# A graph attention layer: the bias products of the edge stage one at a time among transposes and score products, and the scores in two PSUM banks

## What was changed

The bias products leave `edge_project`. Each is now issued alone: those of tile 1 and tile 2 after the second of four transposes in each half of a side, those of tile 3 and of the next group's tile 0 after the first and third tile of the score products. Each pair of heads now has its scores in a bank of its own, in the skip banks of tiles 0 and 1 behind their 264 columns, and ScalarE copies them out in two steps instead of one. The waits follow.

```diff
-        score_ps = vs_ps[:, 1, 0, HV:HV + R * H].rearrange("p (r h) -> p r h", h=H)
+        score_ps = [vs_ps[:, m, 1, HV:HV + 2 * R].rearrange("p (r h) -> p r h", h=2) for m in range(2)]
...
             def edge_running_max(g, j):
 
-                dve.wait_ge(e_score_copied, g + 1)
+                dve.wait_ge(e_score_copied, 2 * g + 2)
...
                 act.wait_ge(e_vs_ps_ready, R * g + r + 1)
-                if r == R - 1:
-                    act.wait_ge(e_score_ready, 2 * g + 2)
+                if r >= 2 and not e_fix(g, 0):
+                    act.wait_ge(e_score_ready, 2 * g + r - 1)
                 nc.scalar.copy(vs[:, j % 4, r, :, :], vs_ps[:, r % 2, :, 0:HV]).then_inc(e_vs_copied, 1)
 
-            def edge_scores(g, j):
+            def edge_scores(g, j, m):
 
                 if e_past(g, -2):
                     act.wait_ge(e_expo_ready, g - 1)
-                act.wait_ge(e_score_ready, 2 * g + 2)
-                nc.scalar.copy(seq[:, j % 2, :].rearrange("p (h t) -> p h t", t=R + 1)[:, :, 1:R + 1],
-                               score_ps.rearrange("p r h -> p h r")).then_inc(e_score_copied, 1)
+                nc.scalar.copy(seq[:, j % 2, :].rearrange("p (h t) -> p h t", t=R + 1)[:, 2 * m:2 * m + 2, 1:R + 1],
+                               score_ps[m].rearrange("p r h -> p h r")).then_inc(e_score_copied, 1)
...
                     edge_copy(i, j, 2)
+                    edge_scores(i, j, 0)
...
                     edge_copy(i, j, 3)
-                    edge_scores(i, j)
+                    edge_scores(i, j, 1)
...
-            def edge_transposes(g, j, side):
+            def edge_bias_rows(g, j, r, side):
+
+                t = R * g + r
+                if side == 0:
+                    if e_past(g, -1) or r >= 2:
+                        pe.wait_ge(e_vs_copied, t - 1)
+                    if r < 2 and e_past(g, -1):
+                        pe.wait_ge(e_score_copied, 2 * (g - 1) + r + 1)
+                at = (WB['v'], WB['s'])[side]
+                nc.tensor.matmul(vs_ps[:, r % 2, side, 0:HV], ones3[:, :], bias3[:, at:at + HV], start=True, stop=False)
+
+            def edge_transposes(g, j, side, bias=None):
...
                     for r in range(R):
                         last = nc.tensor.transpose(hT_ps[:, c, r * P:(r + 1) * P], xn[:, side, (C * r + c) * P:(C * r + c + 1) * P], ident[:, :])
+                        if bias is not None and r == 1:
+                            edge_bias_rows(bias[0], bias[1], bias[2], c)
                     last.then_inc(e_hTps_ready, 1)
...
             def edge_project(g, j, r):
 
-                t = R * g + r
-                if e_past(g, -1) or r >= 2:
-                    pe.wait_ge(e_vs_copied, t - 1)
-                if r == 1 and e_past(g, -1):
-                    pe.wait_ge(e_score_copied, g)
-                for side, at in ((0, WB['v']), (1, WB['s'])):
-                    nc.tensor.matmul(vs_ps[:, r % 2, side, 0:HV], ones3[:, :], bias3[:, at:at + HV], start=True, stop=False)
...
-            def edge_scores(g, j, m):
+            def edge_scores(g, j, m, bias=None):
 
                 pe.wait_ge(e_prod_ready, 2 * g + m + 1)
-                if m == 0:
-                    pe.wait_ge(e_vs_copied, R * g + 2)
                 for r in range(R):
-                    last = nc.tensor.matmul(score_ps[:, r, 2 * m:2 * m + 2], prodT[:, m, r * P:(r + 1) * P], head_sel[:, :], start=True, stop=True)
+                    last = nc.tensor.matmul(score_ps[m][:, r, :], prodT[:, m, r * P:(r + 1) * P], head_sel[:, :], start=True, stop=True)
+                    if bias is not None and r % 2 == 0:
+                        edge_bias_rows(bias[0], bias[1], bias[2], r // 2)
                 last.then_inc(e_score_ready, 1)
...
                 if e_live(i, 1):
-                    edge_transposes(i + 1, j + 1, 0)
+                    edge_transposes(i + 1, j + 1, 0, (i, j, 1))
...
                 if e_live(i, 1):
-                    edge_transposes(i + 1, j + 1, 1)
+                    edge_transposes(i + 1, j + 1, 1, (i, j, 2))
                 if edges:
                     edge_project(i, j, 2)
-                    edge_scores(i, j, 0)
+                    edge_scores(i, j, 0, (i, j, 3))
                     edge_project(i, j, 3)
-                    edge_scores(i, j, 1)
+                    edge_scores(i, j, 1, (i + 1, j + 1, 0))
 
             for side in range(2):
                 edge_transposes(0, 0, side)
+            for side in range(2):
+                edge_bias_rows(0, 0, 0, side)
```

## The computation

```python
h = relu(layernorm(x))
q, k, v = h @ Wq + bq, h @ Wk + bk, h @ Wv + bv      # 4 heads of 64
score = einsum('ehd,ehd->eh', q[src], k[dst]) / 8
a = exp(score - segment_max(score, dst)[dst])
rst = segment_sum(v[src] * (a / segment_sum(a, dst)[dst])[..., None], dst)
skip = h @ Wskip + bskip
gate = sigmoid(concat([skip, rst, skip - rst]) @ Wg + bg)
rst = gate * skip + (1 - gate) * rst
rst = layernorm(rst) * ln_scale + ln_bias
out = x + where(rst > 0, rst, prelu_alpha * rst)
```

## Baseline

| | us |
|---|---|
| median of 3 executions | 2234.18 (2233.61 to 2235.39) |
| profiled execution | 2230.95, its span 2229.3 |
| TensorE products busy | 2036.2 (91%) |
| VectorE busy | 2079.6 (93%) |
| ScalarE busy | 1801.8 (81%) |
| GpSimd busy | 1285.4 (58%) |
| mean granted TensorE clock | 0.979 |

### One profiled run, no edit

How to read it: one execution, slowest core, us unless ns; L and a number is a source line. 1 busy time by engine, 2 the same in 40 slices (tenths; PEclk the granted TensorE clock), 3 DMA queues, 4 the chain that set the end, 5 groups by cost and what they waited for, 6 DMA issues and landing times. The chain is left out here.

```text
span 2229.3 us, 41016 instructions
## 1 busy us (share of the span) xinstructions
PE 2036.2 (91%) x9837; PEld 1437.4 (64%) x9837; DVE 2079.6 (93%) x6479; ACT 1801.8 (81%) x4784; POOL 1285.4 (58%) x1364
## 2 busy tenths in 40 slices
PE   2999999999999999999996999999999999999980
PEld 1666666666666666666664666666666666666650
DVE  6899999999999999999996699999999999999985
ACT  2999999999999999999996566666766667676662
POOL 1344444444444444444676477777777777777733
PEclk9999999999999999999998999999999999999995
DMA  4599999999999999999998223333333333333320
GB/s 143 122 270 270 270 266 273 269 267 270 273 264 275 267 270 267 278 264 269 292 290 224 85 83 110 108 110 106 110 107 98 107 112 107 107 108 107 104 70 30
DMA packets 124713, 413.59 MB, mean 186 GB/s; under 512 B 22312, under 2 KB 23894, under 8 KB 124610
## 3 DMA queue, kind: packets, MB, share of 16 engines
q0 software_dynamic: 57072, 177.94, 37.8%
q1 hardware_dynamic: 67538, 234.61, 27.6%
HBM read 260.26 MB, written 155.87 MB: 187 GB/s over the span
## 5 line engine op out<-in xcount | busy, mean ns | idle before, releaser
L1271 PE MATMUL y_ps<-wd_sb,hTe 128*128 128x257 f32 x3136 | 788.0, 393 | 0.0
L1271 PEld LDWEIGHTS y_ps<-wd_sb,hTe 128*128 128x128 f32 x3136 | 564.7, 190 | 148.9 <-issue 83.9
L1059 ACT ACTIVATE xn<-xt,xbias,rsqrt 128x256 f32<-128x256 f32 x784 | 404.6, 587 | 26.4 <-DVE xbias L558 25.5
L418 POOL TENSOR_TENSOR rsqrt<-moments,guard 128x8 f32<-128x8 f32 (+1 forms) x200 | 39.4, 197 | 605.6 <-DVE moments L549 598.1
L420 POOL TENSOR_TENSOR rsqrt<-rsqrt,nhalf 128x8 f32<-128x8 f32 (+1 forms) x200 | 327.7, 1639 | 15.7
L1090 ACT ACTIVATE prodT<-y_ps 128x256 f32<-128x256 f32 x784 | 286.2, 370 | 8.0 <-PE y_ps L1271 7.8
L544 DVE BATCH_NORM_STATS2 xstats<-xt 128x6 f32<-128x256 f32 x784 | 273.9, 411 | 7.2 <-DMA xt<-in_x 7.2
L513 POOL DMA_INDIRECT out_rows<-ut,idx_b x200 | 249.4, 1247 | 53.9 <-issue 53.9
L1162 ACT COPY vs<-y_ps 128x528 f32<-128x528 f32 x197 | 117.4, 596 | 191.5 <-PE y_ps L1342 112.5
L624 DVE TENSOR_TENSOR wy<-y_ps,lns_bc 128x514 f32<-128x514 f32 x392 | 247.3, 672 | 8.5 <-ACT prodT L1090 8.4
L476 POOL DMA_INDIRECT xsrc<-in_x,idx_b x200 | 214.5, 1073 | 65.1 <-issue 62.4
(11 more groups left out here) (185 smaller groups left out, 3932.2 us busy)
## 6 DMA issues: line engine op xcount, KB each, us to landing
xt<-in_x SPq DMA_DIRECT2D x196, 512.0 KB, 6.8
ut<-in_x POOLq DMA_DIRECT2D x100, 512.0 KB, 7.1
out_rows<-ut SPq DMA_DIRECT2D x100, 512.0 KB, 5.8
vs<-in_x POOLq DMA_DIRECT2D x96, 512.0 KB, 7.1
out_rows<-vs SPq DMA_DIRECT2D x96, 512.0 KB, 5.7
states<-acc SPq DMA_DIRECT2D x49, 536.0 KB, 3.4
xsrc<-in_x,idx_b POOLq DMA_INDIRECT x200, 3.1
xt<-in_x,idx_b POOLq DMA_INDIRECT x200, 2.9
```

The lines of the kernel that those rows point to most:

```text
L1059: last = nc.scalar.activation(xn[:, b, r * F:(r + 1) * F], xt[:, j % XS, r * F:(r + 1) * F], ACT.Identity, bias=xbias[:, b, r:r + 1], scal ...
L1271: last = nc.tensor.matmul(y_ps[:, r, 0:F + 1], hT[:, b, (C * r + c) * P:(C * r + c + 1) * P], wd_sb[:, c, :], start=False, stop=(c == C - 1))
```

## A guess before measuring

TensorE was taken to bound the edge stage: eight single bias products at 2.84 us a group replace four pairs at 2.1, 0.75 more over 49 groups, +37 us to 2271; predicted 2270 us, range 2192 to 2296.

## Measured

The kernel now needs 1.9% more time.

The changed kernel takes 2276.28 us (median of 4, 2275.08 to 2276.98) against 2234.6 us before: ratio 1.0188, 95% interval 1.0172 to 1.0203, slower by 41.7 us or 0.85 us in each of the 49 groups.

What follows compares the result with a forecast made beforehand.

Steps and rivals of the forecast that it cites:

- TensorE bounds the stage: Edge stage: TensorE's products follow each other without a hole, 19.43 us a group, in 49 groups.
- The price of a change of rows: TensorE, between 3-row bf16 and 128-row fp32 products: 0.30 us in and out; single products 0.41 among transposes, 0.30 among scores.
- ScalarE's part costs nothing: Second score copy on ScalarE: under 0.18 us, falls into that engine's waits for TensorE and costs nothing.
- VectorE is the next limit, at about 1.0 us a group: Edge stage: VectorE's waits for kT and eseed, 43.5 us over 44 groups, allow little more gain than that.
- the rival case: Edge stage: single products cost less, 0.5 to 1.0 us a group gained until VectorE limits, near 2195 us; faster 0.33.
- The strongest other side: Bias products: loss belongs to two short ones in a row; a single costs 0.12 to 0.2 us; near 2195; faster 0.33.

## Review

### Why the prediction came true, and where a step was off

**The cause.** The change made the kernel slower by 41.7 us (2276.28 against 2234.6), because TensorE changes eight times a group instead of four from 128-row products to a 3-row one and back, and each round trip costs 0.26 to 0.3 us (2.11 us for the eight and 1.17 for the four, by what all rows in place of three gave back). With the bias products on all 128 rows, their place, dtype and columns kept, the kernel took 2229.2 us: a bias product among transposes cost 0.12 us instead of 0.37 and one among score products 0.03 instead of 0.30. With three rows kept but the two products of a tile side by side at the place of the first, it took 2235.2 us, as before the change. With the pairs back ahead of their tiles and only the score banks and the second copy changed, it took 2233.6 us. So the loss comes neither from the place, the dtype nor the copies, but from the number of changes of rows; of the 0.87 us that a group grew, 0.74 are the products themselves and 0.13 a wait that the longer runs bring with them.

The Trainium skill, TensorEngine Tiling (Array Packing), Key Properties, has a sentence for this: "Changing tiling mode (not just tile) drains the TensorE". The traces agree in so far as no load runs ahead of its product on either side of a 3-row one: the step from a bias product to its successor is 0.21 us with three rows, 0.11 with 128. That the mode is what differs no row of the profile names.

**TensorE bounds the stage: right.** In the edge stage it is recorded as busy 800.00 us of 800 between 1300 and 2100 us, before and after, and the distance from group to group grew from 19.43 to 20.30 us, all but 0.13 of it by its own products.

```profile
1300.00:2100.00 800.00, 800.00 (x3466) 528.41 (x3465) 721.83 (x2405) 542.95 (x1185) 627.67 (x593) 1.00 0.31 102
```

This is the changed kernel by stretch: us, then busy us and instructions of PE, PEld, DVE, ACT and POOL, then the granted clock of TensorE, 1.00 of full speed. The full PE hides that a part of "busy" is waiting in front of a load or a product; only distances between starts show it.

**The price of a change of rows, read off the kernel before: right in kind, a little high.** The prediction priced the change in and out at 0.30 us, and so a single product at 0.41 us among transposes and 0.30 among scores. Measured are 0.37 and 0.30. For the eight that is 2.71 us a group against the 2.84 forecast. The four pairs removed had cost 2.06 us against 2.1. Not foreseen was that the product of values right behind score products takes 0.97 us instead of 0.89, 0.09 us a group. The balance on TensorE is 2.71 + 0.09 - 2.06 = 0.74 us a group. The forecast was 0.75, though its own terms, 2.84 less four pairs at 0.53, give 0.72, which would be 35 us and not 37.

**"ScalarE's part costs nothing": right for the copies, wrong for the chain through ScalarE.** With the score banks and copies alone the kernel took 2233.6 us. But the bias products among the first side's transposes lengthen that run by 0.64 us, ScalarE's second ReLU waits for its end (29.3 us over 125 waits of the ReLUs), and behind it stand in order the norm of an earlier group's output (2.06 us), the copy of the second tile (0.58) and the norm of the rows of the second side, `xn` (2.08), on which TensorE's next transposes wait. In the kernel before this chain ended about 0.3 us ahead of its use (xn done at 1709.12, the transposes at 1709.46); after the change the transposes come 0.13 us late on average, some 6 us in all. 0.74 + 0.13 = 0.87 us, times 49 is 43 us, against 41.7 measured; the first two groups have no such wait and grew by 0.69 us only. That the late transposes come from this chain is read off the rows, and no run isolates it: with the bias products out of the transposes the wait was gone, with pairs among them it was there (0.17 us). So the prediction's 37 us is short by about this wait, and it is in part luck that the products came out so near: 0.13 us a group too many for single products and 0.09 too few for the product of values.

**"VectorE is the next limit, at about 1.0 us a group": wrong as to engine and amount.** It bore on the rival case only. With single bias products on 128 rows the first groups were 18.0 us apart, 1.4 less than in the kernel before, so VectorE let more than 1.0 us through. After seven groups the distance went to 19.4; TensorE then waited for the normed rows, and VectorE for the gather of source rows (47.5 us over 37 waits). With pairs on 128 rows, which take about 1.2 us a group off TensorE, twenty groups ran at 18.3 to 18.4 us before the same happened, and only 0.42 us a group came out as time (2214.1 us). The prediction had looked only at how long VectorE waits. GpSimd, which issues the gathers and scatters, had waited 0.57 us a group for VectorE in the kernel before, and with 128 rows it waited for no other engine until the end of the stage; with pairs its scatters took 1.08 us each while the groups ran at 18.3 to 18.4 us, and 1.45 us when they ran at 19.4; with single products they took 1.45 us from the start. By these rows GpSimd is the limit; no run takes work off it to prove that, and why its scatters grew longer stays open.

**The strongest other side, that a single product hides its neighbour's load and costs 0.12 to 0.2 us: did not happen with three rows (0.37 and 0.30).** It is what the 128-row product does (0.12 among transposes and 0.03 among score products).

### What to carry to other kernels

A product on a few rows between full-array products pays for the change in and out, here 0.26 to 0.3 us a round trip, more than twice the 0.11 us that its columns take: put such products side by side, or give them all rows with zeros, which costs memory and here no time (20 us of 2234 gained with the pairs left where they stood). When instructions are moved into a run that another engine reads from, count the longer run along the whole chain back to the engine that runs it. And before counting on a gain, take the slack of each engine behind the limit, the one that issues the gathers too, and look at the first groups apart from the later ones: a mean over the stage hides a limit that sets in only when a lead is used up.

### What the runs showed of the hardware beyond that

Among score products, whose loads (0.10 us apart) and not their two columns set the pace, a 128-row bias product of 264 columns costs 0.03 us: the next load starts together with it (both at 1708.22 in the trace with single 128-row products), so its columns run while that load is under way. The load of a 3-row bias is recorded with 0.09 us and that of a 128-row one, among transposes, with 0.10: fewer rows make it hardly shorter. The Trainium skill, TensorE: Matmul & The Clock Gate, LDWEIGHTS, says that the time goes by the columns and not by the rows, and these rows agree.
